# Causal masks applied by GpSimd after the exponential, and context and square weights handed over transposed

### What does this kernel compute?

```python
# a0
qh, kh = q @ Wq.T, ctx @ Wk.T            # 16 heads of 8
vh = ctx @ Wv.T + bv
mask = triu(ones(S, S), k=0).at[0, 0].set(False)
probs = softmax(where(mask, -inf, qh @ kh.T * scale))
out = (probs @ vh) @ Wo.T + bo
# f0
scores = where(tril(ones(s, s)), q @ k.T / sqrt(4), -inf)
attn = softmax(scores)
# a1: as a0 with biases and rotation, and no mask
x = x + a0(layernorm(x), ctx); x = x + f0(layernorm(x)) + experts
x = x + a1(layernorm(x), ctx); x = x + experts(x)
```

### Which lines change?

In the causal layers the transposed scores get no mask product. The exponential takes a bias of -50, and POOL then writes zeros over the masked part of the diagonal blocks of `PT` with `affine_select`, one instruction for a pair of heads in `f0` and two in `a0` (columns 1 to 127, and column 0). `values` waits for POOL (`masked`) and no longer for ACT. On POOL the eight masks of a batch stand between the three pieces of the split. The row maxima keep their mask products. The context arrives transposed and is loaded straight into `xcT`; the square weights arrive transposed, in one transfer, into `w_T`.

```diff
-            sp.dma_start(ctx_sb[par][:], ctx_in.rearrange("b (i p) d -> b p i d", p=P)[par]).then_inc(A[L.name][f"ctx{par}"], 16)
+            sp.dma_start(xcT[par][:, S:2 * S], ctx_in[par]).then_inc(A[L.name][f"ctx{par}"], 16)
...
-            for n, w in enumerate(w_square):
-                sp.dma_start(w_nat[:, n, :], w).then_inc(loaded["square"], 16)
+            sp.dma_start(w_T[:], w_square).then_inc(loaded["square"], 16)
...
-                            sp.wait_ge(s["f_ready"], Batch(r, par).of(L.fills("f"), L.filled("xT")))
-                            sp.dma_start(ctx_sb[par][:], fill[bass.ds(2 * r + (2 + par), 1)].rearrange(
-                                "b p i d -> p (b i) d")).then_inc(s[f"ctx{par}"], 16)
+                            sp.wait_ge(s["w_ready"], Batch(r, par).of(L.fills("w"), L.filled("v")))
+                            sp.dma_start(xcT[par][:, S:2 * S], ctx_in[bass.ds(2 * r + (2 + par), 1)].rearrange(
+                                "b d t -> d (b t)")).then_inc(s[f"ctx{par}"], 16)
...
+            def mask(b, p):
+
+                pool.wait_ge(s["exp"], b.of(8, p + 1))
+                pool.sem_inc(stands["pool"], 1)
+                diagonal = PT[p % 4][:].rearrange("p u (c t) -> p u c t", t=S)
+                if L.name == "a0":
+
+                    pool.affine_select(diagonal[:, :, :, 1:P], diagonal[:, :, :, 1:P], [[0, 2], [0, TPB], [1, P - 1]],
+                                       ALU.is_gt, 0.0, base=1, channel_multiplier=-1)
+                    last = pool.affine_select(diagonal[:, :, :, 0:1], diagonal[:, :, :, 0:1], [[0, 2], [-1, TPB], [0, 1]],
+                                              ALU.is_ge, 0.0, base=0, channel_multiplier=-1)
+                else:
+                    last = pool.affine_select(diagonal[:, :, :, 0:P], diagonal[:, :, :, 0:P], [[0, 2], [0, TPB], [1, P]],
+                                              ALU.is_ge, 0.0, base=0, channel_multiplier=-1)
+                last.then_inc(masked, 1)
...
             def step(at):
                 if at.f and L.rope:
                     rotate(at.f)
                 if at.g and not L.late:
                     deviations(at.g)
+                masks_of(at.b, 0, 2)
                 if at.f:
-                    split(at.f)
+                    split_rest(at.f)
+                masks_of(at.b, 2, 4)
+                if at.f:
+                    split_copies(at.f)
+                masks_of(at.b, 4, 8)
+                if at.f:
+                    split_low(at.f)
                 if at.g and L.late:
                     deviations(at.g)
...
-                n = 512 if L.ctx else S
-                act.activation(xcT[f.par][:, 0:n], item(f, "xT")[:, 0:n], ACT.Copy).then_inc(s["f_act"], 1)
+                act.activation(xcT[f.par][:, 0:S], item(f, "xT")[:, 0:S], ACT.Copy).then_inc(s["f_act"], 1)
...
                 act.activation(PT[p % 4][:, :, 0:L.cols], ST[p % 2][:, :, 0:L.cols], ACT.Exp,
-                               scale=L.scale).then_inc(s["exp"], 1)
+                               bias=exp_shift[:] if L.causal else 0.0, scale=L.scale).then_inc(s["exp"], 1)
...
-                if L.ctx:
-                    pe.wait_ge(s[f"ctx{f.par}"], f.half * 16 + 16)
-                    for i in range(TPB):
-                        last = pe.transpose(bank[:, S + i * P:S + (i + 1) * P], ctx_sb[f.par][:, i, :], ident_f)
                 last.then_inc(s["f_ready"], 1)
...
-                    last = pe.matmul(bank[:, 0:S], KS[b.par][:, h, 0:P], rhs, start=True, stop=not L.causal)
+                    last = pe.matmul(bank[:, 0:S], KS[b.par][:, h, 0:P], rhs, start=True, stop=True)
                     if L.causal:
-                        pe.matmul(bank[:, 0:P], ident_b, masks[:, 3 + mask_of(L, 0), :], start=False, stop=True)
-                        pe.matmul(bank[:, S:S + P], KS[b.par][:, h, P:S], rhs[:, P:S], start=True, stop=False)
-                        last = pe.matmul(bank[:, S:S + P], ident_b, masks[:, 3 + mask_of(L, 1), :],
-                                         start=False, stop=True)
+                        last = pe.matmul(bank[:, S:S + P], KS[b.par][:, h, P:S], rhs[:, P:S], start=True, stop=True)
...
             def values(b, q):
 
-                pe.wait_ge(s["exp"], b.of(8, 2 * q + 2))
+                if L.causal:
+                    pe.wait_ge(masked, Batch(b.half + (B // 2 if L.rope else 0), b.par).of(8, 2 * q + 2))
+                else:
+                    pe.wait_ge(s["exp"], b.of(8, 2 * q + 2))
...
-            pe.wait_ge(loaded["square"], 16 * 8)
-            for n in range(8):
-                last = pe.transpose(W[n // 4][:, (n % 4) * P:(n % 4 + 1) * P], w_nat[:, n, :], ident_f)
-                if n % 4 == 3:
-                    last.then_inc(wT_made, 1)
-            pe.wait_ge(wT_copied, 2)
-            pe.wait_ge(zeroed, 7)
-            pe.wait_ge(pool_ready, 4)
+            pe.wait_ge(loaded["square"], 16)
+            pe.wait_ge(zeroed, 12)
```

More of the change, by code:

```diff
@@ L33 @@
 NEG = -1e30
+SHIFT = -50.0
 PARTS = 3
@@ L262, in program @@
         hmask = sb("hmask", [P, 6])
+        exp_shift = sb("exp_shift", [P, 1])
         rope_t = sb("rope_t", [P, 48])
-        w_nat = U2[:, 0:8, :]
         w_T = sb("w_T", [P, 8, P])
@@ L280, in program @@
         cp_sb = sb("cp_sb", [P, NE, 4, P])
-        ctx_sb = [sb(f"ctx{p}", [P, TPB, D]) for p in range(2)]
         xn = sb("xn", [P, TPB, D])
@@ L373, in program @@
         stands = {n: sem(f"stands_{n}") for n in ("pe", "dve", "pool", "sp")}
-        pool_ready = sem("pool_ready")
+        masked = sem("masked")
         zeroed = sem("zeroed")
@@ L377, in program @@
         ksel_set = sem("ksel_set")
-        wT_made = sem("wT_made")
-        wT_copied = sem("wT_copied")
         N_SMALL = 14
@@ L413, in program @@
         loads_before = 16 * BLOCKS // RING
-        back_in = [(loaded["x"], 16), (loaded["consts"], 16), (loaded["square"], 16 * 8), (loaded["small"], 16 * N_SMALL)]
+        back_in = [(loaded["x"], 16), (loaded["consts"], 16), (loaded["square"], 16), (loaded["small"], 16 * N_SMALL)]
         block = stack.enter_context(nc.Block())
@@ L499, in _ @@
                     s = A[L.name]
-                    fill = ctx_in.rearrange("b (i p) d -> b p i d", p=P)
                     if n == 0:
@@ L503, in _ @@
                     else:
-                        sp.wait_ge(A[LAYERS[0].name]["f_ready"], B * LAYERS[0].fills("f"))
+                        sp.wait_ge(A[LAYERS[0].name]["w_ready"], B * LAYERS[0].fills("w"))
                         sp.sem_inc(stands["sp"], 1)
@@ L547, in rotate, with split_rest @@
                 pool.tensor_tensor(whole(qk_s), whole(qk_s), whole(qk_t), ALU.add).then_inc(s["qk"], 1)
-            def split(f):
+            def split_rest(f):
                 slots = slots_of(L, f)
@@ L554, in split @@
                 pool.sem_inc(stands["pool"], 1)
-                at = lambda k: f.of(SPLIT_STEPS, k)
                 for a in range(2):
@@ L558, in split, with split_copies @@
                                        ALU.subtract).then_inc(s["split"], 1)
-                pool.wait_ge(s["split"], at(2))
+            def split_copies(f):
+                slots = slots_of(L, f)
+                pool.wait_ge(s["split"], f.of(SPLIT_STEPS, 2))
                 pool.sem_inc(stands["pool"], 1)
@@ L563, in split, with split_low @@
                 pool.tensor_copy(slots[:, 1, :, 1:5:3, :], bcast(sv(rest, 1), 2, 2)).then_inc(s["split"], 1)
-                pool.wait_ge(s["split"], at(4))
+            def split_low(f):
+                slots = slots_of(L, f)
+                pool.wait_ge(s["split"], f.of(SPLIT_STEPS, 4))
                 for a, low, mid in ((0, 5, 3), (1, 2, 1)):
@@ L568, in split, with masks_of @@
                                        ALU.subtract).then_inc(s["split"], 1)
+            def mask(b, p):
[11 more added lines that the diff above has]
+                last.then_inc(masked, 1)
+            def masks_of(b, lo, hi):
+                if b and L.causal:
+                    for p in range(lo, hi):
+                        mask(b, p)
             def step(at):
@@ L664, in _ @@
         def _(pool):
[L665 to L668, removed]
+            pool.memset(exp_shift[:], SHIFT).then_inc(zeroed, 1)
+            pool.memset(half_neg[:], -0.5).then_inc(zeroed, 1)
+            pool.memset(eps_t[:], EPS).then_inc(zeroed, 1)
+            pool.memset(zero_row[:], 0.0).then_inc(zeroed, 1)
+            pool.memset(ones_b[:], 1.0).then_inc(zeroed, 1)
             for T in VA:
@@ L671, in _ @@
             pool.memset(m_tok[:], 0.0).then_inc(zeroed, 1)
-            pool.wait_ge(pool_ready, 4)
-            pool.wait_ge(zeroed, 3)
+            pool.wait_ge(zeroed, 8)
             for T in VA:
@@ L878, in _ @@
         def _(act):
[L879 to L883, removed]
+            act.wait_ge(zeroed, 12)
             for L in LAYERS:
@@ L1330, in _ @@
             dve.wait_ge(consts_cast, 6)
-            dve.wait_ge(zeroed, 7)
```

(10 more changed lines are left out.)

### Where does the old version spend its time?

How to read it: one execution, slowest core, us unless ns; L and a number is a source line. 1 busy time by engine, 2 the same in 40 slices (tenths; PEclk the granted TensorE clock), 3 DMA queues, 4 the chain that set the end, 5 groups by cost and what they waited for, 6 DMA issues and landing times.

```text
span 920.4 us, 18337 instructions
## 1 busy us (share of the span) xinstructions
PE 684.3 (74%) x6329; PEld 488.0 (53%) x6330; DVE 532.4 (58%) x1425; ACT 379.4 (41%) x658; POOL 304.5 (33%) x405
## 2 busy tenths in 40 slices
PE   2599999856999998545777813788988875189970
PEld 2478787734777776342344412456655545167650
DVE  4777766625778876464333341888888735701113
ACT  2266565522465555312333401276666551033320
POOL 2422211004223310223777612232232001367772
PEclk9999999975899999756999965699999995589995
DMA  6800000000000000010111252000000001021115
GB/s 193 263 13 9 6 0 1 1 1 1 1 2 2 0 2 1 12 35 21 48 50 47 42 141 65 7 6 8 6 0 1 2 1 46 13 47 43 46 47 149
DMA packets 36306, 31.77 MB, mean 35 GB/s; under 512 B 4775, under 2 KB 30714, under 8 KB 36244
## 3 DMA queue, kind: packets, MB, share of 16 engines
q1 hardware_dynamic: 31124, 21.48, 8.1%
q0 software_dynamic: 5120, 9.46, 4.0%
HBM read 21.48 MB, written 10.49 MB: 35 GB/s over the span
## 4 chain that ended last, share of the span: by engine, by line
PE 53%; DVE 20%; issue 10%; DMA 7%; POOL 4%; ACT 4%; SPq 1%; DVEq 0%; POOLq 0%; ACTq 0%
PE OT L1508 7%; DVE row_max L990 7%; PE W L1454 6%; PE ST L1485 4%; PE W L1436 4%; PE ST L1732 3%; PE W L1457 2%; PE W L1402 2%; PE ST L1688 2%; PE OT L1743 2%; PE W L1743 2%; PE ST L1489 1%; DMA PT<-token_rows,in_from 1%; PE ST L1488 1%; PE ST L1487 1%
## 5 line engine op out<-in xcount | busy, mean ns | idle before, releaser
L990 DVE TENSOR_REDUCE row_max<-W 128x4 f32<-128x512 f32 (+1 forms) x320 | 205.3, 683 | 74.5 <-PE W L1457 55.7
L761 ACT ACTIVATE PT<-ST 128x768 f32<-128x768 f32 (+1 forms) x192 | 161.9, 879 | 82.2 <-PE ST L1489 56.8
L1454 PE MATMUL W<-KS,QS 96*128 96x256 bf16 (+1 forms) x768 | 134.6, 269 | 25.2 <-DVE KS L982 8.1
L1454 PEld LDWEIGHTS W<-KS,QS 96*128 96x128 bf16 x768 | 72.9, 102 | 64.9 <-issue 15.7
L1485 PE MATMUL ST<-QS,KS 128*128 128x256 bf16 x384 | 101.2, 276 | 2.6 <-DVE QS L1009 2.0
L1508 PE MATMUL OT<-PT,VA 128*32 128x256 f32 (+1 forms) x1536 | 89.1, 350 | 1.0 <-ACT PT L761 1.0
L1457 PE MATMUL W<-const_b 128*128 128x128 bf16 x512 | 85.8, 229 | 0.0
L547 POOL TENSOR_TENSOR qk_s<-qk_s,qk_t 128x256 f32<-128x256 f32 (+1 forms) x16 | 15.9, 995 | 184.2 <-DVE qk_t L955 184.2
L1436 PE MATMUL W<-const_b,parts 128*96 128x128 bf16 x640 | 57.4, 237 | 12.9 <-POOL parts L567 9.0
L531 POOL TENSOR_TENSOR rstd<-var_eps,half_neg 128x2 f32<-128x2 f32 x24 | 16.9, 705 | 141.6 <-DVE var_eps L917 141.6
L751 ACT ACTIVATE KS<-W,hmask 96x1024 bf16<-96x1024 bf16 (+1 forms) x64 | 53.0, 891 | 20.0 <-PE W L1436 19.7
(11 more groups left out here) (222 smaller groups left out, 1421.1 us busy)
## 6 DMA issues: line engine op xcount, KB each, us to landing
w_sb<-block_out SPq DMA_DIRECT2D x16, 256.0 KB, 4.5
ctx<-in_ctx SPq DMA_DIRECT2D x16, 128.0 KB, 2.1
w_sb<-in_L_ffn_w SPq DMA_DIRECT2D x2, 1024.0 KB, 7.3
cf_sb<-in_L_ffn_c_fc SPq DMA_DIRECT2D x1, 2048.0 KB, 15.4
token_rows<-tokens SPq DMA_DIRECT2D x8, 256.0 KB, 2.3
block_out<-zero_row SPq DMA_DIRECT2D x1, 2048.0 KB, 9.1
out<-X SPq DMA_DIRECT2D x4, 256.0 KB, 2.4
const_f<-const_c SPq DMA_DIRECT2D x1, 720.5 KB, 8.6
```

The lines of the kernel that those rows point to most:

```text
L761: act.activation(PT[p % 4][:, :, 0:L.cols], ST[p % 2][:, :, 0:L.cols], ACT.Exp, scale=L.scale).then_inc(s["exp"], 1)
L990: dve.tensor_reduce(row_max[:, i, h:h + k], bank[:, 0:k * t].rearrange("p (h t) -> p h t", t=t), AX.X, ALU.max).then_inc(s["w_dve"], 1)
L1454: last = pe.matmul(bank[:, j * t:(j + 1) * t], QS[m.par][0:MROW, h // L.per_group, i * P:(i + 1) * P], KS[m.par][0:MROW, h, 0:t], start=Tr ...
```

### How long did it take before?

| | |
|---|---|
| time, median of 3 runs | 923.71 us (922.43 to 924.73) |
| profiled execution | 922.18 us, span 920.4 us, mean granted clock 0.874 |
| busy share PE / PEld / DVE / ACT / POOL | 74% / 53% / 58% / 41% / 33% |
| L1487, L1489 PE, identity x mask in the transposed scores | 256 each, 56.4 us busy each |
| L1457 PE, identity x mask in the row scores | 512, 85.8 us busy |
| L761 ACT, exponentials | 192, 161.9 us busy |
| L990 DVE, row maxima | 320, 205.3 us busy |

### Faster or slower?

Run time went down by 0.56%.

The changed kernel takes 917.78 us (915.40 to 918.36, 5 runs) against 923.12 us in the same comparison: ratio 0.9944, interval 0.9922 to 0.9965. That is 5 us faster, where 20 had been forecast. The profiled execution took 916.48 us, span 914.8.

The account below looks back on a forecast made before the run. The prediction took TensorE to set the pace in the two causal attention layers (busy 59.43 of 60 us). It summed 19 + 4 + 2 - 5 = 20 us less, so about 903 us, range 882 to 924.

Parts of the forecast that it names:

- The selects on POOL: Causal layers: eight masks per batch on POOL, 0.6 to 1.0 us each, fit its room; 0.3 us per batch charged, 5 in all.
- The removed mask products: Transposed scores of the causal layers: 512 products at 0.056 us, at most 29 us; 60 to 75% counted, about 19 us.
- The context transposes: 32 transposes on TensorE, 8 to 10 us in all; 4 us counted as gain, since part is hidden.
- The start: First transpose of xn runs at 15.80 us though xn is there since 13.8; about 2 us gained.
- The length of a batch: Causal layers: a batch of about 13 us, into which POOL's 5 to 8 us of masks and some 4 would fit.
- the rival by which POOL would pace the layers: Both causal layers: selects of about 1.6 us, POOL needs 17 us per batch, about 945 us; chance of slower 0.14.

### Why the prediction had the direction right and the size wrong

The forecast was 903 us, 20 us less, from four terms. Measured were 917.8 us, 5 us less, a quarter of the forecast gain. The main cause is the wait of TensorE for the selects: with the selects left out the changed kernel takes 901.4 us, ratio 0.9794 to the kernel before instead of 0.9944, so by the ratios they give back 13.8 us (give or take 2.6 us) of what the removed mask products brought. Ratios are used here and below, since the kernel before stood at 923.1 us in one comparison and at 921.2 or 921.4 us in the others. TensorE's idle time before the value products is 14.5 us with the selects and 0.9 us without.

- **The selects on POOL, charged 0.3 us per batch, 5 us in all.** This is the step that failed. The select itself was estimated well (0.64 us, or 0.84 us for the two of a pair in a0), and POOL had room. But the room of an engine says nothing of the delay through it. At the end of a step only four row scores, about 0.8 us of TensorE's time, lie between the third and the last value group. They cover the last exponential, which ends 0.22 us before the last row score starts. They do not cover the exponential and the selects in series, which end 0.97 us later still: the last value group comes 0.66 us later, and the third one waits 0.19 us. With the selects of the last two pairs alone the kernel took 914.0 us (ratio 0.9924), 12.0 us above the kernel without; with the other six alone it took 907.4 us (0.9844), 4.6 us above it. The whole cost is 0.86 us per batch by the times, and 1.1 us in a0 and 1.0 in f0 by the steps of the profiles: about three times the charge.
- **What else was on that path.** The bias read from a tile lengthens each exponential of 128 x 768 from 0.81 to 0.90 us, on the same path; with an immediate 0.0 in a0 a step was 0.22 us shorter. The Trainium skill, in "ScalarE: Activation LUTs", section "What ACT_TABLE_LOAD costs", says that each per-partition pointer operand adds about 93 ns to an ACTIVATE; the 90 ns here agree. The low parts of the split behind the last select cost 0.15 us per step of a0: with them moved ahead of the last four selects the step took 18.82 us for 18.97 (kernel 915.1 us). The prediction had named this place and put it into the same 0.3 us.
- **The removed mask products, counted at 19 us of at most 29.** Right in size. With the mask products put back in place of the selects the kernel took 920.0 us (ratio 0.9979), and with neither 901.4 us (0.9794). The difference is 1.85%, 17 us, with the slower exponentials already in it. A step of a0 fell from 19.42 to 17.86 us, by 1.56 of the 32 x 0.056 = 1.8 us removed, and a step of f0 from 19.34 to 18.16, by 1.18. In a0 TensorE set the pace more nearly alone than was assumed.
- **The context transposes, counted at 4 us.** That is about the time they took of TensorE: 0.22 us for the pair of a batch in the middle of a0, 3.5 us for 16 batches. But they brought nothing that can be seen: with only the arrival of the context and of the weights changed, a step of a0 took 19.42 us for 19.40, and the whole gain was 1.9 us. The product behind them that turns the maxima waits for three DVE operations that follow the last reduction, and it starts 0.98 us after the transposes of xn in both kernels; the context transposes had filled that wait. That TensorE is 99% busy did not mean that each of its instructions was on the path.
- **The start, counted at 2 us.** The first transpose of xn does run 2.56 us sooner, and the kernel with only the context and the weights changed is 1.9 us faster (interval 0.6 to 3.2), which fits. How much of the start reaches the end stays open: in the one profile of that kernel 2.4 us were gained at the first transpose and 0.8 us were left at the first copy of the attention output.
- **The length of a batch, taken as about 13 us.** Wrong: it was 19.4 us before the change. It made POOL look fuller than it is (10.7 of 18.9 us in a step of a0 of the changed kernel), and the rival by which POOL would pace the layers, 945 us, was further off than its chance of 0.14 said: even at its 17 us per batch POOL would not have been the slowest.

Of the 15 us that the sum missed, some 9 lie in the selects (13.8 us for 5), some 4 in the context and the start together (1.9 us for 6) and some 2 in the removed products (17 us for 19). The three measured terms come from the same ratios, so that they add up to the measured gain is no further evidence. The waits before the value products are: 13.6 us apart with and without the selects.

### What carries over to other kernels?

When work moves from a busy engine to an idle one, price two things apart: the time that the busy engine gets back, and the latency that the new stop adds between producer and consumer. Look for the place with the least other work to cover it, here the last group of a step; the average room of the idle engine says nothing of it. And a high busy share does not put each instruction on the path: ask which other wait ends at the same place.

### What was not expected of the hardware?

While POOL ran the subtraction for the low parts (L569, two instructions from 118.15 to 119.44), a small DVE operation with two SBUF inputs stretched. In the timeline of DVE in the changed kernel:

```profile
118.66 0.20 DVE L1022 TENSOR_SCALAR m_tok<-row_max 128x32 bf16<-128x32 f32 x1
118.89 0.61 DVE L1024 TENSOR_TENSOR max_hi<-row_max,m_tok 128x32 f32<-128x32 f32 x1
119.53 0.18 DVE L1026 TENSOR_SCALAR m_tok<-max_hi 128x32 bf16<-128x32 f32 x1
```

The operation L1024 took 0.61 us. This happened in five steps of a0, in each of which L569 was running. In the step before these, where L569 ended at 62.42 and L1024 started at 62.50, it took 0.19 us, and so it did with the low parts moved ahead, where POOL is idle beside it:

```profile
118.24 0.19 DVE L1024 TENSOR_TENSOR max_hi<-row_max,m_tok 128x32 f32<-128x32 f32 x1
```

The Trainium skill, in "SBUF — State Buffer", section "SBUF: two separate sides", has DVE and GpSimd share a pair of ports as an exclusive lock, held for a whole instruction, and counts DVE operations with two SBUF inputs among its users when the GpSimd operation reads SBUF. The trace agrees: the stretched operation ended at 119.50, 0.06 us after L569. In this step the 0.4 us were not what held TensorE up: L1026 was done at 119.71, and the product that needs its output started at 119.99, behind the products on the low parts:

```profile
119.50 0.65 PE L1459 MATMUL W<-const_b,parts 128*96 128x128 bf16 x8
...
119.99 0.28 PE L1490 MATMUL W<-const_b,m_tok 128*128 128x128 bf16 x2
```
